# Order of the first transfers in the experts' block: small rows ahead of the three extra weight units

**Trace summary.** One profiled execution on the slowest core, in us unless ns is written; L12 is line 12 of the kernel. 1 busy time (PEld: TensorE's weight loads), 2 busy tenths in 40 slices (PEclk: granted clock), 3 DMA queues, 4 the chain that ended last, 5 costly groups with the idle time before them and its releaser, 6 DMA issues. The chain is left out here.

```text
span 1633.4 us, 26576 instructions
## 1 busy us (share of the span) xinstructions
PE 1390.1 (85%) x9904; PEld 868.9 (53%) x9904; DVE 807.7 (49%) x2200; ACT 443.5 (27%) x939; POOL 232.1 (14%) x208
## 2 busy tenths in 40 slices
PE   6899999998689999999999985866666666668996
PEld 3777777775467777777777753211111111116663
DVE  0656667767556767676767663100000000003997
ACT  2434443342134343434343431000000000001333
POOL 1111111110022222222222211000000000001221
PEclk9899999999899999999999996899889888988999
DMA  9342212322123111152111106999999999981563
GB/s 357 118 126 91 90 60 85 91 79 77 65 110 126 44 58 39 67 214 81 41 58 39 51 30 247 372 423 427 423 425 427 424 425 427 424 352 52 183 216 129
DMA packets 76034, 309.17 MB, mean 189 GB/s; under 512 B 9803, under 2 KB 14923, under 8 KB 58552
## 3 DMA queue, kind: packets, MB, share of 16 engines
q1 hardware_dynamic: 74680, 307.91, 48.9%
q0 software_dynamic: 1024, 0.27, 0.1%
q10 hardware_dynamic: 256, 0.00, 0.0%
HBM read 274.33 MB, written 33.82 MB: 189 GB/s over the span
## 5 line engine op out<-in xcount | busy, mean ns | idle before, releaser
L1406 PE MATMUL exp_bank<-all_ring,exp_hm 128*32 128x512 f32 x976 | 150.0, 728 | 102.9 <-DMA all_ring<-in_e_W 54.5
L1442 DVE TENSOR_TENSOR exp_gu<-exp_up,exp_gate 128x512 f32<-128x512 f32 x16 | 11.1, 692 | 400.2 <-ACT exp_gate L1451 400.2
L152 PE MATMUL mix_bank<-all_ring,mxw_win 128*128 128x256 f32 x672 | 156.6, 386 | 2.1 <-POOL all_ring L850 2.1
L152 PEld LDWEIGHTS mix_bank<-all_ring,mxw_win 128*128 128x128 f32 x672 | 126.5, 192 | 28.5 <-issue 9.0
L1406 PEld LDWEIGHTS exp_bank<-all_ring,exp_hm 128*32 128x32 f32 x976 | 30.6, 121 | 207.7 <-DMA all_ring<-in_e_Wg 77.6
L1159 POOL TENSOR_TENSOR crs_pr<-crs_pr,crs_rden 128x1232 f32<-128x1232 f32 x32 | 71.9, 2248 | 408.8 <-DVE crs_rden L1126 408.8
L1428 PE MATMUL exp_bank<-all_ring,exp_guT 128*32 128x512 f32 x512 | 112.1, 650 | 15.5 <-DVE exp_guT L1445 12.5
L964 PE MATMUL crs_bank<-crs_x1T,att_q_w 128*128 128x128 f32 x1024 | 121.4, 278 | 0.7 <-ACT crs_x1T L1038 0.7
L964 PEld LDWEIGHTS crs_bank<-crs_x1T,att_q_w 128*128 128x128 f32 x1024 | 118.6, 194 | 1.6 <-ACT crs_x1T L1038 1.1
L999 PE MATMUL crs_bank<-att_o_w,crs_yT 128*128 128x512 f32 x256 | 118.3, 605 | 0.0
L728 PE MATMUL mix_bank<-mxw_wout,all_ring 128*128 128x512 f32 x256 | 112.7, 593 | 1.6 <-DVE all_ring L778 1.6
(11 more groups left out here) (270 smaller groups left out, 2262.5 us busy)
## 6 DMA issues: line engine op xcount, KB each, us to landing
all_ring<-in_e_W SPq DMA_DIRECT2D x62, 2048.0 KB, 26.1
all_ring<-in_e_Wg SPq DMA_DIRECT2D x31, 2048.0 KB, 27.3
all_ring<-in_xT SPq DMA_DIRECT2D x8, 1024.0 KB, 7.8
all_ring<-scratch_rates SPq DMA_DIRECT2D x64, 128.0 KB, 4.1
all_z<-in_x SPq DMA_DIRECT2D x16, 512.0 KB, 4.0
crs_x<-scratch_x SPq DMA_DIRECT2D x32, 256.0 KB, 2.8
scratch_x<-crs_x SPq DMA_DIRECT2D x32, 256.0 KB, 2.0
scratch_x2T<-crs_x2T SPq DMA_DIRECT2D x32, 256.0 KB, 2.0
```

What stands on the lines that cost most here:

```text
L152: last = nc.tensor.matmul(bank[:, i * BT:(i + 1) * BT], hold["win"][:, k, m * P:(m + 1) * P], hold["xT"][b % 2][:, k, :], start=(k == 0), ...
L1406: last = nc.tensor.matmul(bank[w][q * ROWS:(q + 1) * ROWS, :], hm[u][:, k, :], weights[:, at:at + FQ], start=(k == 0), stop=False)
```

**Timings so far.**

| | before |
|---|---|
| median of three runs | 1642.09 us (1636.29 to 1642.18) |
| the profiled execution's own time | 1635.03 us |
| its span in the profile | 1633.4 us |
| mean granted clock of TensorE | 0.943 |
| busy share PE / DVE / ACT / POOL | 85% / 49% / 27% / 14% |
| HBM read, written | 274.33 MB, 33.82 MB |

**Computes.**

```python
q = broadcast(slot_query, (Bx, 16, D))
o = q + mha(q, x, x, d_Wq, d_bq, d_Wk, d_bk, d_Wv, d_bv, d_Wo, d_bo)   # slots gather from tokens
h = layernorm(o, e_ln_g, e_ln_b)                                       # one row per expert
u = silu(einsum('besd,edf->besf', h, e_W1) + e_b1)                     # E = 16, D = 512, F = 2048
g = silu(einsum('besd,edf->besf', h, e_Wg) + e_bg)
o = o + einsum('besf,efd->besd', u * g, e_W2) + e_b2
out = mha(x, o, o, c_Wq, c_bq, c_Wk, c_bk, c_Wv, c_bv, c_Wo, c_bo)     # tokens read the slots
```

**Patch.** Four issues on SyncE change places. The three fetches of extra units, which stood before, between and behind the small rows, now stand one behind the other after all small rows; the row d_bv moves to the front. No instruction of another engine and no wait is changed.

```diff
-                fetch_extra(0)
+                sp.dma_start(dbv[:], io["d_bv"]).then_inc(s["dbv_in"], 16)
                 sp.dma_start(dbo, broadcast(io["d_bo"].rearrange("(o n) -> o n", o=1), [ROWS, D])).then_inc(s["rows_in"], 16)
                 for dst, src in ((slot, io["slot"]), (ln_g, io["e_ln_g"]), (ln_b, io["e_ln_b"]), (b2, io["e_b2"])):
                     for b in range(BATCH):
                         sp.dma_start(dst[b * SLOTS:(b + 1) * SLOTS, :], src).then_inc(s["rows_in"], 16)
-                fetch_extra(1)
-                sp.dma_start(dbv[:], io["d_bv"]).then_inc(s["dbv_in"], 16)
-                fetch_extra(2)
+                for unit in range(EXTRA):
+                    fetch_extra(unit)
                 for dst, src in ((cbk, io["c_bk"]), (cbv, io["c_bv"]), (cbq, io["c_bq"])):
                     sp.dma_start(dst[:], src).then_inc(s["comb_w_in"], 16)
```

**After the run.** About level: a run takes 0.21% less time than it did.

The changed kernel took 1635.96 us (median of 18 runs, 1632.29 to 1638.97); the kernel before, with its first three runs among 18, 1639.58 us. The ratio is 0.9979 with a 95% interval of 0.9970 to 0.9988: 0.2% faster, some 3.6 us (2.0 to 4.9 by the interval).

A forecast was written before the change was run, and what follows sets the result against it. The experts' block was taken as bound by the transfer queue. Closing the hole (3.7 us), less the late start (3.3 to 4.5), plus perhaps half of 3.9 us, gave about 1.5 us gained: 1640.5 us, between 1634 and 1644.5.

The forecast's parts named there:

- The claim that a shorter head counts only through the transfers: Experts' block: less TensorE time in the head brings nothing itself, only where it starts transfers that would otherwise not run.
- The term for the hole: At the first ring fetch, 1024.0 to 1028.5 us, only 77 GB/s move; closing this should gain 3.7 us.
- The term for the late start: At the block's start, the first extra unit issued about 4.5 us later should cost 3.3 us, 4.5 at worst.
- The term for the thin stretches: At 999 to 1024 and 1028.5 to 1050 us, 3.9 us short of full rate; perhaps half returns with deeper backlog.
- The head: L1641, L1558's normalisation, expert 0 and the ring fetches should move up about 4.4 us once d_bv lands earlier.
- The rival: At the first ring fetch, transfers lack outstanding work: hole stays, 4.5 us late start added, about 1646.5 us; no separate chance.

**Why the prediction was right in its range and its mechanism.**

It forecast a small gain, 1.5 us, within 0.5%, at 1640.5 us between 1634 and 1644.5. Measured were 1635.96 us, 0.21% less than before, in the range. The point itself was counted from 1642.09 us, the median of the first three runs; from 1639.58 us, the median of 18, the same gain gives 1638.1 us. By the times the gain was 3.6 us (2.0 to 4.9), so the forecast size was too small. In the transfer stream, for which the sum was made, 2.4 us were won, 1.56 of them visible at the stream's mark (TensorE's first read of the last expert's fourth weight unit, counted from the block's first issue) in the first pair of traces.

**Main cause.** The small row d_bv was issued behind two 2 MB units and landed 9.5 us later; VectorE waited for it, the whole head up to the first expert waited with it, and the first ring fetch (the first transfer into a buffer that expert 0 has read) came when everything issued had already landed, so the transfer engines, which bound the experts' block, stood nearly still for some 4 us. Issued ahead of the units, the row lands in 1.8 us. With this row alone moved to the front the kernel took 1634.62 us against 1640.61 (ratio 0.9964, 0.9949 to 0.9980), and the stream met the last expert 3.1 us earlier than in the first trace of before. That shows the cause by itself.

**The claim that a shorter head counts only through the transfers** held. In five kernels the bytes moved in the block's first 60 us (means of 388, 377, 358, 328 and 308 GB/s) order the moment at which the last expert's weights are met. From there to 445 us the rate was 425 or 426 GB/s in all.

**The term for the hole**, 3.7 us, was sized nearly right. Between 28 and 33 us after the block's first issue the rate rose from 143 to 415 GB/s, between 33 and 37 us from 328 to 428: (5 x 272 + 4 x 100) / 425 = 4.1 us.

**The term for the late start**, 3.3 to 4.5 us, was put somewhat too high: in the first 5 us the rate fell from 308 to 61 GB/s, 5 x 247 / 425 = 2.9 us. With the d_bv row alone moved, the first 5 us kept 259 GB/s and the stream met the last expert 1.5 us earlier than with the whole change. With only the nine other rows moved ahead of the first unit, the start fell to 66 GB/s, the head came later and not earlier, and the kernel took 1642.88 us, a ratio of 1.0015 (1.0001 to 1.0029). So in the stream the rest of the change gives back part of what the one row earns. The times alone do not show it: 1634.62 us with the row alone and 1635.85 with the whole change, with intervals that overlap.

**The term for the thin stretches**, half of 3.9 us, came out at 1.1 us net (five stretches between 5 and 60 us: -0.1, +1.0, -0.4, -0.2 and +0.8 us). In all 2.4 us of transfer time were won in the first 60 us of the first pair of traces, and 1.56 us of them show at the mark. The other 0.8 us were not lost: behind the mark the changed kernel had 0.36 MB less left to move (2.18 instead of 2.54 MB), which is 0.85 us at 425 GB/s.

**Luck.** The forecast's terms add up to 1.2 to 2.4 us, the measured ones to 2.3. Hole and late start came out better than forecast and the thin stretches worse, so the errors partly cancelled; the half for the thin stretches was a guess, and no row had sized it.

**The head** moved up 4.7 us where 4.4 was forecast, and the first ring fetch 6.3 us. The difference is the product with d_Wo, which ran at a higher TensorE clock: it took 3.62 us, behind 1.4 us of idle time and at a granted clock of 1.00 (the upper of the two levels), instead of 5.26 us behind 6.1 us of it at a mean of 0.68. The prediction had not counted on that, and it brought nothing more: in a second trace of the changed kernel the first ring fetch went out 1.6 us later (27.61 us instead of 26.01), still without a hole, and the mark stood at 461.44 us instead of 461.46.

**The rival** that was named, the hole stays and the late start is added, to 1646.5 us, did not come about. Both halves of it are seen in the kernel that moved only the nine other rows, where the transfers stood at 1 GB/s for 4 us; there the first ring fetch came later still, at 36.87 us. Contiguity of the units, the other explanation, fell with the kernel that issued all three units at once ahead of the rows: 1647.78 us, the slowest.

**What stays open.** The times give 3.6 us (2.0 to 4.9), and 4.8 us by the medians of a second set (interval 2.0 to 6.2). At the mark the traces give 1.4 to 2.5 us, depending on which of three traces of before is taken; two of these three are from another chip than the second trace of the changed kernel. With the bytes behind the mark counted in, the stream's gain is 2.1 to 3.2 us, inside both intervals. Whether the part behind the mark, 0.6 to 0.9 us, reaches the end of the kernel is not shown: with equal marks, the changed kernel's two spans ended 638.93 and 636.25 us after the block's first issue. Part of what the times show beyond the stream goes with TensorE's clock. Its mean over the run averaged 0.936 in the 32 runs of the kernel before, 0.938 in 12 of the changed kernel and 0.940 with the one row moved, and among the 32 the time falls as the clock rises (correlation -0.8). A straight line fitted to the runs of all five kernels puts the change at 3.1 us and the one row at 3.4 us at equal clock, an estimate with a standard error of 0.6 us each. Whether the change itself raises that clock is not shown.

**What to carry to other kernels.**

Where a stage is bound by the transfer queue, look for the moment at which the queue runs dry, and ask which small transfer the next issue waits for. Put that one row ahead of the bulk units, and only as many rows as the wait needs: each issue ahead of the first unit took some 0.45 us here, and in the first 5 us, which ten of them nearly fill, 61 GB/s moved instead of 308. A rate per few microseconds at the head of the stage shows both effects, and a mark at its end, counted from the stage's first issue, measures them better than spans do: two traces of the changed kernel agreed to 0.02 us at the mark and three of the kernel before to 1.1 us, while the spans ended up to 2.7 us apart. What is still to be moved at the mark belongs to the count.

**What the runs showed of the hardware.**

A 2 KB transfer took 1.8 us with nothing ahead of it, 9.5 us behind two units of 2 MB issued 5.1 and 0.5 us before it, and 13.0 us behind two units both issued within 1 us before it. The Trainium skill, "DMA: Bandwidth & Descriptors", section "Anatomy of one DMA — SWDGE (gpsimd) path", gives about 2.0 us as the fixed cost of a transfer issued by GpSimd; these were issued by SyncE and landed in 1.8 to 2.0 us, close to it.

The same products of TensorE in the head took one of two durations or something between, in executions of the same kernel too: the 32 matmuls with d_Wv took 3.81 and 6.11 us in two traces of the kernel before, 3.81 and 5.43 in two of the changed one. The product with d_Wo went with the idle time before it: 3.62 us at a granted clock of 1.00 in the three traces in which TensorE had waited 1.4 us, 5.26 to 6.35 us at a mean of 0.57 to 0.68 in the five in which it had waited 3.8 to 11.7 us.
